# Turned contexts from DMA, normed on GpSimd, in place of TensorE's transposes, in a cross-attention on eight cores

## The edit

From the second context on, TensorE's transposes are gone. The host's turned copy of the context (`ctx_T`, which the kernel already has for a later layer) is loaded into `columns`. The means and reciprocal roots of the rows are stored to DRAM, loaded back spread over all partitions (`stat_rows`, 1 MB), and GpSimd subtracts and multiplies, 8 operations of 128x512 for each context. The rows' norms move from VectorE to ScalarE, with a shift that GpSimd makes. The rows are loaded twice, once for the statistics and once for the norm, and there is one pair `z_hi`, `z_lo` in place of two. Three and two small matmuls stand ahead of the key bias at the start, and the first loads for the self-attention and the experts wait for other semaphores.

```diff
+    columns = weights.take("columns", [P, KT, S])
+    stat_rows = weights.take("stat_rows", [P, 2, S])
     wk_hi = weights.take("wk_hi", [P, KT, H * DH], F32R)
     wk_lo = weights.take("wk_lo", [P, KT, H * DH], F32R)
     zT = [weights.take(f"zT_{n}", [P, KT, S], F32R) for n in ("hi", "lo")]
...
     keys = [mem.of(f"keys{i}").take(f"keys{i}", [P, HALF, S]) for i in range(2)]
     wv = mem.of("wv").take("wv", [P, KT, H * DH])
@@ -317,6 +315,11 @@
     latT = mix[:, 1].rearrange("p a h n -> p (a h n)")[:, 0:KT * T].rearrange("p (k t) -> p k t", k=KT)
...
+    ctx_mv = [ctx_work.mv, small.take("ctx_mv1", [P, ST, 2])]
+    ctx_rstd = [ctx_work.rstd, small.take("ctx_rstd1", [P, ST])]
+    ctx_shift = [small.take(f"ctx_shift{i}", [P, ST]) for i in range(2)]
+    stats_d = nc.dram_tensor("stats_spread", (2, S), F32).ap()
+    minus = small.take("minus", [P, ST])
 
     keys_ps = [ps[:, 0, :], ps[:, 1, :]]
...
-    FIRST_NORM_AT, ROUND_AT = {0: slice(0, 4), 2: slice(4, 6), 3: slice(6, 8)}, (3, 5)
+
+    COLUMNS_AT = ((0, 3), (0, 4), (0, 6), (1, 0))
+    SCALE_AT = ((1, 6), (1, 7), (0, 0), (0, 1), (0, 2), (0, 3), (0, 4), (0, 5))
+    FIRST_SCALE_AT = {2: (0, 1), 3: (2, 3), 4: (4,), 5: (5,), 6: (6,), 7: (7,)}
+    STATS_AT = {(0, 5): slice(0, 3), (0, 6): slice(3, 4), (0, 7): slice(4, 7), (1, 0): slice(7, 8)}
+    AGGREGATE_AT = (1, 1)
+    NORM_AT = {(1, 4): slice(0, 2), (1, 5): slice(2, 4), (1, 7): slice(4, 6), (0, 0): slice(6, 8)}
+    ROUND_AT = ((1, 6), (0, 2))
...
+        def load_columns(b):
+            if b > 1:
+                sp.wait_ge(zT_ready, 2 * KT * b)
+            sp.dma_start(columns[:], A["ctx_T"][b].rearrange("(k p) s -> p k s", p=P)).then_inc(columns_ready, 16)
+
+        def store_stats(b):
+            sp.wait_ge(ctx_work.rstd_ready, b + 1)
+            if b > 1:
+                sp.wait_ge(columns_ready, 32 * (b - 1))
+            for i, column in enumerate((ctx_mv[b % 2][:, :, 0], ctx_rstd[b % 2][:])):
+                sp.dma_start(stats_d[i].rearrange("(t p) -> p t", p=P), column, allow_slow_non_contiguous=True).then_inc(rows_stored, 16)
+                stores.append(16)
+
+        def spread_stats(b):
+            if b > 1:
+                sp.wait_ge(columns_scaled, 2 * KT * (b - 1))
+            sp.wait_ge(rows_stored, sum(stores))
+            sp.dma_start(stat_rows[:], stats_d.unsqueeze(0).to_broadcast([P, 2, S])).then_inc(columns_ready, 16)
+
         def load_context(b):
-            sp.wait_ge(z_split, 2 * b)
-            sp.wait_ge(z_turned, 2 * KT * b)
             sp.dma_start(raw, ctx_d[b]).then_inc(ctx_loaded, 16)
+
+        def load_ahead(u):
+            if u % 2 == 0 and u // 2 + 2 < B:
+                sp.wait_ge(z_split, u + 2)
+                load_context(u // 2 + 2)
+            elif u % 2 == 0 and u // 2 + 2 == B:
+                sp.wait_ge(z_split, u + 2)
+                load_context(B - 1)
+            elif u % 2 == 1 and u // 2 + 2 < B:
+                b = u // 2 + 2
+                sp.wait_ge(ctx_work.var_ready, b + 1)
+                load_context(b - 1)
+                store_stats(b)
+                load_columns(b)
+                spread_stats(b)
 
         def spread_sums(u):
             sp.wait_ge(mix_copied, KT * u + 1)
             row = mix[0:1, 0, (u // 2) % 2, 8 * (u % 2):8 * (u % 2) + 8, :]
             sp.dma_start(sums[:], row.rearrange("p h (q c) -> p (h q) c", c=4)).then_inc(den_gathered, 16)
+            load_ahead(u + 1)
             if u == UNITS - 3:
                 load_next()
             sp.wait_ge(den_inverted, u + 1)
-            sp.dma_start(sums_d.rearrange("j a (q c) -> (j a q) c", c=4), sums[:]).then_inc(den_stored, 16)
-            sp.wait_ge(den_stored, 16 * (u + 1))
+            sp.dma_start(sums_d.rearrange("j a (q c) -> (j a q) c", c=4), sums[:]).then_inc(rows_stored, 16)
+            stores.append(16)
+            sp.wait_ge(rows_stored, sum(stores))
             if u >= 4:
                 sp.wait_ge(out_mm, u // 4)
             for a in range(2):
                 sp.dma_start(rden[64 * a:64 * a + 64, (u % 2) * HALF:(u % 2) * HALF + HALF, (u // 2) % 2, :],
                              sums_d[:, a, :].unsqueeze(0).to_broadcast([64, HALF, N])).then_inc(rden_spread, 16)
 
+        sp.wait_ge(z_split, 2)
+        sp.wait_ge(z_turned, 2 * KT)
         load_context(1)
-        for u in range(UNITS):
-            if u > 0:
-                spread_sums(u - 1)
-            if u % 2 == 0 and u // 2 + 2 < B:
-                load_context(u // 2 + 2)
+        load_columns(1)
+        store_stats(1)
+        spread_stats(1)
+        sp.wait_ge(ctx_work.var_ready, 2)
+        load_context(2)
+        for u in range(1, UNITS):
+            spread_sums(u - 1)
...
         def context_root(b):
             pool.wait_ge(ctx_work.var_ready, b + 1)
-            nc.gpsimd.tensor_tensor(out=ctx_work.rstd[:], in0=ctx_work.var[:], in1=c.half[:], op=ALU.pow).then_inc(ctx_work.rstd_ready, 1)
+            rstd, shift = ctx_rstd[b % 2], ctx_shift[b % 2]
+            last = nc.gpsimd.tensor_tensor(out=rstd[:], in0=ctx_work.var[:], in1=c.half[:], op=ALU.pow)
+            if b > 0:
+                step.link(last)
+                step.link(nc.gpsimd.tensor_tensor(out=shift[:], in0=ctx_mv[b % 2][:, :, 0], in1=minus[:], op=ALU.mult))
+                last = nc.gpsimd.tensor_tensor(out=shift[:], in0=shift[:], in1=rstd[:], op=ALU.mult)
+            last.then_inc(ctx_work.rstd_ready, 1)
...
+        def scale_columns(b, n):
+            k, hf, scale = n // 2 % KT, n // (2 * KT), n % 2
+            piece = columns[:, k, hf * HS:(hf + 1) * HS]
+            if n == 0:
+                pool.wait_ge(columns_ready, 32 * b)
+            last = nc.gpsimd.tensor_tensor(out=piece, in0=piece, in1=stat_rows[:, scale, hf * HS:(hf + 1) * HS],
+                                           op=ALU.mult if scale else ALU.subtract)
+            if scale:
+                last.then_inc(columns_scaled, 1)
+            else:
+                step.link(last)
+
...
+                if u % 2 == 1 and t == 2 and u // 2 + 2 < B:
+                    context_root(u // 2 + 2)
+                for step_of in columns_steps(u, t):
+                    scale_columns(*step_of)
...
@@ -494,16 +577,28 @@
 
         def round_context(b, hf):
             act.wait_ge(z_normed, 2 * b + hf + 1)
-            if b >= 2:
-                act.wait_ge(mix_mm, 2 * (b - 1) * ST)
-            nc.scalar.copy(z_hi[b % 2][:, halves(hf), 1:], raw[:, halves(hf), 1:]).then_inc(z_rounded, 1)
-
-        def keep_turned(b, hf, k):
-            act.wait_ge(z_turned, 2 * KT * b + KT * hf + k + 1)
             if b >= 1:
-
-                act.wait_ge(key_mm, (2 * b - 1) * ST + HALF * (hf + 1))
+                act.wait_ge(mix_mm, (2 * b - 1) * ST + HALF * (hf + 1))
+            nc.scalar.copy(z_hi[:, halves(hf), 1:], raw[:, halves(hf), 1:]).then_inc(z_rounded, 1)
+
+        def context_norm(b, tiles):
+            act.wait_ge(ctx_work.rstd_ready, b + 1)
+            act.wait_ge(ctx_loaded, 16 * norm_load(b))
+            for t in range(ST)[tiles]:
+                last = nc.scalar.activation(raw[:, t, :], raw[:, t, :], ACT.Identity, bias=ctx_shift[b % 2][:, t:t + 1],
+                                            scale=ctx_rstd[b % 2][:, t:t + 1])
+                if t % (ST // 2) == ST // 2 - 1:
+                    last.then_inc(z_normed, 1)
+
+        def keep_turned(hf, k):
+            act.wait_ge(z_turned, KT * hf + k + 1)
             nc.scalar.copy(zT[0][:, k, hf * HS:(hf + 1) * HS], turn_ps).then_inc(zT_high, 1)
+
+        def round_columns(b, hf, k):
+            act.wait_ge(columns_scaled, 2 * KT * (b - 1) + KT * hf + k + 1)
+            act.wait_ge(key_mm, (2 * b - 1) * ST + HALF * (hf + 1))
+            at = slice(hf * HS, (hf + 1) * HS)
+            nc.scalar.copy(zT[0][:, k, at], columns[:, k, at]).then_inc(zT_high, 1)
 
...
-                if u % 2 == 0 and t in ROUND_AT and u // 2 + 1 < B:
-                    round_context(u // 2 + 1, ROUND_AT.index(t))
-                group = turn_group(u, t)
-                if group and t < ST - 1:
-                    keep_turned(*group)
                 if key_ahead(u, t):
                     swap_key(*key_ahead(u, t))
-                if group and t == ST - 1:
-                    keep_turned(*group)
+                if columns_group(u, t):
+                    round_columns(*columns_group(u, t))
+                b, at = (u + 1) // 2, (u % 2, t)
+                if 0 < b < B and at in NORM_AT:
+                    context_norm(b, NORM_AT[at])
+                if 0 < b < B and at in ROUND_AT:
+                    round_context(b, ROUND_AT.index(at))
...
+            step.link(last)
+
+        def aggregate(b):
+            mv = ctx_mv[b % 2]
+            for t in range(ST):
+                last = nc.vector.bn_aggr(mv[:, t, :], ctx_work.stats[:, t, :])
+            step.link(last)
```

(118 more changed lines are left out.)

## The program it belongs to

```python
def _L0_xattn_ref(latents, context, cos, sin, ln_lat_g, ln_lat_b, ln_ctx_g, ln_ctx_b, Wq, Wkv, Wo, bo):
    lat = layer_norm(latents, ln_lat_g, ln_lat_b)
    ctx = layer_norm(context, ln_ctx_g, ln_ctx_b)
    q = (lat @ Wq).reshape(b, n, HEADS, DHEAD).transpose(0, 2, 1, 3)
    kv = ctx @ Wkv
    k, v = jnp.split(kv, 2, axis=-1)
    ...
    k = apply_rope(k, cos[None, None], sin[None, None])
    scale = DHEAD ** (-0.5)
    attn = jnp.einsum('bhnd,bhsd->bhns', q, k) * scale
    attn = jnp.clip(attn, -11.0, 11.0)
    attn = jax.nn.softmax(attn, axis=-1)
    out = jnp.einsum('bhns,bhsd->bhnd', attn, v)
    out = out.transpose(0, 2, 1, 3).reshape(b, n, INNER)
    return out @ Wo + bo
```

## Baseline

| what | value |
|---|---|
| time, median of 3 runs | 774.65 us (774.25 to 774.74) |
| the profiled execution | 777.27 us, span 775.6 us on core 1 |
| cores 0 and 1, 4 to 7 | spans 770.3 to 775.6 us, mean granted clock 0.958 to 0.961 |
| cores 2 and 3 | spans 756.6 and 755.9 us, mean granted clock 0.999 and 0.996 |
| core 1, busy of the span | TensorE 753.4 us, VectorE 556.5, ScalarE 409.8, GpSimd 224.6 |
| core 1, 180 to 530 us | TensorE busy 348.70 of 350.00 us, VectorE 301.44, ScalarE 229.27, GpSimd 129.47 |
| transposes of the contexts (line 789) | 128 of 128x128, median 273 ns |
| sum of two key parts on GpSimd (line 453) | 128x512, mean 1280 ns |
| norm of a tile of rows on VectorE (line 603) | 128x256, mean 621 ns |
| rows' load to `room`, 1024 KB | median 7.5 us from issue to landing |
| store of the sums, 2 KB (line 407) | 4.5 us to landing (2.8 to 5.7) |
| spread of the sums, 64 KB (line 412) | 2.9 us to landing, from 190 to 560 us |

### Profiler output for the unedited kernel

How to read it: one execution, slowest core, us unless ns; L and a number is a source line. 1 busy time by engine, 2 the same in 40 slices (tenths; PEclk the granted TensorE clock), 3 DMA queues, 4 the chain that set the end, 5 groups by cost and what they waited for, 6 DMA issues and landing times.

```text
span 775.6 us, 11906 instructions; the slowest of 8 cores (755.9 to 775.6 us)
## 1 busy us (share of the span) xinstructions
PE 753.4 (97%) x4344; PEld 607.9 (78%) x4344; DVE 556.5 (72%) x1092; ACT 409.8 (53%) x721; POOL 224.6 (29%) x256
## 2 busy tenths in 40 slices
PE   8899999999999999999999999999999999999897
PEld 6578888888888888888888888888776466778844
DVE  4868888769787988987989998778556653334323
ACT  3757556665575677575667667567523313320331
POOL 2453253234333433432433433234610100001000
PEclk9988888888999999999999999999999999999999
DMA  8610010020002002002000200006079981999810
GB/s 227 184 35 1 15 41 7 1 62 8 1 9 54 8 2 62 8 1 62 1 8 7 56 8 7 2 8 163 8 213 304 293 265 59 257 272 298 274 62 3
DMA packets 56377, 65.10 MB, mean 84 GB/s; under 512 B 14760, under 2 KB 47992, under 8 KB 56320
## 3 DMA queue, kind: packets, MB, share of 16 engines
q1 hardware_dynamic: 56320, 64.36, 29.1%
HBM read 64.22 MB, written 0.10 MB: 83 GB/s over the span
## 4 chain that ended last, share of the span: by engine, by line
PE 79%; DVE 9%; issue 7%; ACT 2%; DMA 2%; POOL 1%; SPq 0%; POOLq 0%; DVEq 0%; ACTq 0%
PE ps L218 14%; PE ps L820 14%; PE ps L219 14%; PE ps L220 14%; PE ps L1712 4%; PE ps L1735 4%; PE ps L866 2%; PE ps L876 2%; PE ps L789 2%; DMA room<-in_ctx 2%; DVE ksin L622 1%; DVE kcos L620 1%; PE ps L797 1%; PE ps L162 1%; DVE room L603 1%
## 5 line engine op out<-in xcount | busy, mean ns | idle before, releaser
L453 POOL TENSOR_TENSOR keys<-kcos,ksin 128x512 f32<-128x512 f32 x128 | 163.9, 1280 | 317.6 <-DVE ksin L622 317.6
L522 ACT ACTIVATE p_hi<-clipped 128x512 fp32r<-128x512 f32 x128 | 81.2, 635 | 177.8 <-DVE clipped L631 177.8
L820 PEld LDWEIGHTS ps<-qblk,keys 128*128 128x128 f32 x1024 | 138.8, 199 | 13.6 <-DVE p_lo L639 2.0
L820 PE MATMUL ps<-qblk,keys 128*128 128x128 f32 x1024 | 142.0, 284 | 1.2 <-POOL keys L453 1.2
L631 DVE TENSOR_SCALAR clipped<-ps 128x512 f32<-128x512 f32 x128 | 87.7, 685 | 51.3 <-PE ps L820 49.8
L218 PE MATMUL ps<-zT_hi,wk_hi 128*128 128x512 f32 x256 | 116.1, 454 | 1.5 <-DVE zT_lo L655 1.2
L218 PE MATMUL ps<-p_hi,z_hi 128*128 128x512 f32 x256 | 104.2, 407 | 1.7 <-ACT mix L534 1.7
L219 PE MATMUL ps<-zT_lo,wk_hi 128*128 128x512 f32 x256 | 103.5, 404 | 0.0
L220 PE MATMUL ps<-zT_hi,wk_lo 128*128 128x512 f32 x256 | 103.4, 404 | 0.0
L220 PE MATMUL ps<-p_hi,z_lo 128*128 128x512 f32 x256 | 102.6, 401 | 0.0
L219 PE MATMUL ps<-p_lo,z_hi 128*128 128x512 f32 x256 | 102.4, 400 | 0.0
(11 more groups left out here) (333 smaller groups left out, 941.1 us busy)
## 6 DMA issues: line engine op xcount, KB each, us to landing
columns<-in_ctx_T SPq DMA_DIRECT2D x8, 1024.0 KB, 9.4
context<-in_ctx SPq DMA_DIRECT2D x8, 1024.0 KB, 13.2
e_up<-in_L_ffn_W SPq DMA_DIRECT2D x8, 1024.0 KB, 15.8
e_down<-in_L_ffn_W SPq DMA_DIRECT2D x8, 1024.0 KB, 16.6
room<-in_ctx SPq DMA_DIRECT2D x7, 1024.0 KB, 7.5
e_up<-in_L_ffn_w SPq DMA_DIRECT2D x8, 512.0 KB, 10.2
e_down<-in_L_ffn_w SPq DMA_DIRECT2D x8, 512.0 KB, 11.3
spiral_w<-in_L_attn_w SPq DMA_DIRECT2D x2, 1024.0 KB, 9.9
```

Source lines behind the costliest of these rows:

```text
L453: nc.gpsimd.tensor_tensor(out=keys[u % 2][:, t % HALF, (t // HALF) * HS:(t // HALF + 1) * HS], in0=kcos[t % 2][:], in1=ksin[t % 2][:], op= ...
L522: nc.scalar.activation(p_hi[n % NH][:], clipped[n % 2][:], ACT.Exp, scale=DH ** -0.5)
L820: last = nc.tensor.matmul(score_ps[t % 2][:, j * P:(j + 1) * P], keys[u % 2][:, j, t * P:(t + 1) * P], qblk[u % 2][:, j].rearrange("p a n ...
```

## On the chip

The kernel now needs 23.3% more time.

The changed kernel takes 961.67 us (951.54 to 965.76, 4 runs) against 774.69 us before (774.25 to 775.27): a ratio of 1.2327, 95% interval 1.2219 to 1.2435. The forecast was 765 us with a range of 752 to 779. The profiled execution took 958.51 us; its slowest core, 4, spans 956.8 us, and the others 924.7 to 956.6. The kernel before, run again beside the experiments, took 772.67 to 869.12 us beside the first four and 759.61 to 785.07 us beside the last two, because in some executions the cores of one die run at a lower granted clock; so differences of some 10 us between experiments are not read, and where such executions weigh on a median, the undisturbed ones stand beside it. Waits and spans come from the profiled executions.

A forecast was written before the change was run, and what follows sets the result against it. TensorE was taken to bound the front stage until about 560 us. 774.65 - 12.9 for transposes + 1 for small matmuls + 3 for queue waits gave about 765.7, with the low clock's share 765 us; range 752 to 779.

The forecast's parts named there:

- the strongest way to a slower kernel: Odd units: scattered 4-byte stores over 15 us, GpSimd and VectorE stalling about 5 us in six units, near 790 us; slower 0.14.
- 3 us for the whole chain: DMA queue in odd units: rows, statistics, columns and spread precede the reciprocals' store; VectorE's waits lose 3 us in all.
- 1 us lost in each of units 3, 7 and 11: Reciprocals land 5 to 10 us later, VectorE waits; TensorE's lead absorbs 2 to 3 us, leaving 1 us each.
- the pessimistic case: Six odd units: stores over 15 us, stalls of about 5 us on GpSimd and VectorE, end near 790 us; slower 0.14.
- the clock to be unchanged: First 200 us: the clock of 0.81 stays in the likeliest case; without it the time would be near 747 us.
- the added work lands on engines with room: Per context of 58 us: GpSimd gets 10 us, ScalarE takes eight row norms, VectorE loses them at 0.62 us each.
- 12.9 us for 28 groups: Front stage: 28 of 32 groups of four transposes leave TensorE, 0.46 us each, saving 12.9 us.
- the queue's new work would delay the sums' return in units 3, 7 and 11: DMA queue: behind a statistics store and two more megabytes the reciprocals land 5 to 10 us later; VectorE waits.

## Review

### Why the prediction was wrong

**The main cause: the scattered stores.** The changed kernel writes the means and the reciprocal roots of a context's rows (its statistics) to DRAM in elements of four bytes, 2048 for each context. From their issue to the next transfer that waits for them pass 16.6 to 25.5 us. With both stored in runs of 32 bytes (the shift in place of the means) and all other operations and transfers kept, that is 2.0 us, and the kernel takes 821.92 us instead of 961.67: 140 of the 187 us lost. The forecast named these stores as the strongest way to a slower kernel and still counted 3 us for the whole chain, as 1 us lost in each of units 3, 7 and 11, taking the price from a store of 2 KB in 128 pieces (4.5 us). The step that failed is this term: it measured 22.07 us of VectorE's idle time in unit 7 alone. Even the pessimistic case (stores of over 15 us, about 5 us of stall in six units, 790 us) had the stores about right and the stall too small, as in that unit GpSimd stood still for 15.86 us, VectorE for 22.07 and TensorE for 18.03.

**What stands behind the stores.** SyncE issues in order, so the store of the inverted sums, ready at 391.28 us, goes out at 413.38; VectorE waits 71.6 us in all for their return, and GpSimd, which also works in order, 115.5 us for the spread statistics ahead of the keys that it must add. The kernel before with the same two stores added, read by nobody, takes 819.97 to 887.38 us: the late return of the sums alone costs about 45 us (its fastest run against 774.69). The rest of the 140 us was not taken apart; GpSimd's wait and the lower clock lie in it. For while the engines wait, TensorE's granted clock falls too: 0.80 between 390 and 430 us, and 0.872 over the span of core 4 where before it was 0.959 on core 1. These are means of its levels; where TensorE had stood still for 18.03 us, it was granted 0.59 from 428.5 to 440 us, mostly the lower of its two levels, 1.2 and 2.4 GHz, and a matmul took 0.63 us instead of 0.39. That is why TensorE is busy 42.6 us longer with fewer matmuls. The forecast held the clock to be unchanged, which was a second step that failed.

**The second cause: ScalarE's order in a step.** The forecast said that the added work lands on engines with room, and counted it by busy time. The busy times were fair (VectorE 540.5 us, ScalarE 441.7, GpSimd 304.3), but the change also puts ScalarE's rounding of columns and rows behind its key copies, and VectorE needs it in the same step. VectorE idled 1.12 us for each rounding of columns, and a step took 5.1 to 5.5 us instead of 3.6. With store and spread left out for all contexts but the first, the kernel still took 812.74 to 816.27 us in its undisturbed runs; with the rounding ahead of the copies as well, 788.63 us. This cause, some 26 us, was not seen at all.

**What was right, and what came of it.** A group of four transposes costs 0.46 us of TensorE's time: with the stores and the order out of the way, steps with a rounding of columns come every 3.63 us, where a step with a group took 4.10. But the forecast's 12.9 us for 28 groups did not reach the kernel. Over four units TensorE needs 128.0 us then, and 128.5 before, though eight groups are 3.7: it now waits for ScalarE's copy of the weighed rows behind a unit's end, 1.79 us where a rounding of columns stands ahead of that copy and 0.55 us where two row norms do; before, its only wait for the copy in these units was 0.65 us, and that one stayed (0.77). That the queue's new work would delay the sums' return in units 3, 7 and 11 was right as a mechanism. So was the size that the further megabytes give it: with 32-byte runs the sums' spread is issued 10.4 us after their store (256.08 to 266.52) instead of 4.5, and VectorE waits 3.84, 4.45 and 3.75 us in these units.

**What stays open.** With both causes removed the kernel takes 786.25 us, 21 more than forecast. On its slowest core the start is no part of that: the first value products come at 197.95 us, before at 196.69. From there to the value products at 579.15 us it takes 381.2 us, where before the same stretch took 373.3: 7.9 us more, and the gain of 12.9 us is missing besides. TensorE waits 15.8 us for ScalarE's copy of the weighed rows, where before it waited 1.7 us, and VectorE 10.5 us for the sums; no run moved the roundings and norms that stand ahead of the copy, so what a better order would give is not shown. Nor is it shown why four-byte stores take this long: the number of pieces, their neighbouring places in DRAM and the eight cores that store at the same time were changed together or not at all.

The Trainium skill, "DMA: Bandwidth & Descriptors", Rules for kernel authors, says that a strided last dimension becomes one descriptor per element and should be made contiguous. The trace agrees on the count: 14896 more packets under 512 bytes, against 14336 elements; the price of some 20 us is the runs'.

### What to carry to other kernels

Before a small tensor is stored in another order, count its pieces and not its bytes, and look at what else the same queue and the same in-order engines must do behind it. Room on an engine, read from busy times, says nothing of a ring: for each added operation ask which engine waits for it in the same step, and what stands before it in its own engine's order. Here an operation moved behind two copies of 0.6 us cost a whole 1.5 us a step, though both engines had time. And a wait that counts several transfers on one semaphore takes the time of the slowest: two stores that nobody read delayed a third by some 16 us.

### What the runs showed of the hardware

Two scattered stores of 1024 four-byte elements each took 16.6 to 25.5 us together, and one of them beside a store in 32-byte runs 18.5 to 19.4 us, on core 4 both, always read up to the next transfer that waits for them: the time does not halve with the elements. The stores of 4 KB in 32-byte runs landed after 1.4 and 1.5 us (medians). The elements are not long under way themselves. In one odd unit of core 0 the trace's 2080 packets of four bytes run from 381.80 to 383.12 us, and the transfer that waits for the stores is issued at 393.74; in between the 4 KB packets of the columns' load, issued right behind, take 0.7 to 2.9 us on average, where with 32-byte runs most take 0.2. That load lands after 26.3 us (median, core 4) instead of 7.1. So a load that waits for nothing of theirs was slow behind these stores too.

VectorE's difference of two SBUF tiles of 128x512 takes 0.691 us at best and 1.44 us median in the changed kernel. In the kernel without the later contexts' stores and spreads one started at 305.27 and ended at 306.77, while GpSimd's scaling ran from 304.93 to 306.21; another ran from 300.19 to 301.63 beside GpSimd's from 299.79 to 301.07. Both end 0.56 us after GpSimd's does, and GpSimd's own time stays at 1.28 us. The Trainium skill, "SBUF — State Buffer", Who interferes with whom, says that a VectorE instruction with two SBUF inputs contends with a GpSimd instruction that reads SBUF, that the shared ports are an exclusive lock, and that issue order decides who blocks. The traces agree: VectorE began second both times, and it was the one that ended late. From PSUM the same difference took 0.68 us before, so turning on TensorE also kept VectorE out of GpSimd's way; with ScalarE's order put back TensorE did not feel it (1.40 us median, and steps of 3.63 us).
